# Moving the gates and factors of one attention chunk from the end of the first FFN group into the front and its sixth unit

### Which function is being tuned?

```python
h = layernorm(x)
q, k, v = h @ Wq, h @ Wk, h @ Wv
beta  = sigmoid(h @ Wb + bb)
delta = softplus(h @ Wd + bd)
# over t:  S = beta_t[:, None] * S + delta_t[:, None] * (k_t v_t^T);  o_t = q_t S
x = x + o @ Wo
h = layernorm(x)
quantize = lambda w: clip(round(w / (mean(abs(w)) + 1e-8)), -1, 1)
x = x + (sigmoid(h @ quantize(w1).T) * (h @ quantize(w2).T)) @ quantize(w3).T
```

### What does the change do?

`GATED` is 4. The exponentials of chunk 4 move from unit 11 of group 0 into the front, where the ninth absolute sum stood, and that sum moves behind `vcopy(6)`. VectorE's gates of chunk 4 move from unit 11 to the end of unit 5; GpSimd's gates and factors of chunk 4 move from behind the group into its unit 3, behind the rounding. The exponentials of chunk 5 move from unit 12 to unit 11. Chunk 4's temporaries lie in the last tiles of `w3T`, and the transposing transfer into tile 8 waits for them.

```diff
--- before.py
+++ after.py
@@ -135,6 +135,12 @@
         u2_kept = nat[1][:, 3 * H:3 * H + 2 * HP].rearrange("p (s n) -> p s n", s=2)
         u3_kept = nat[1][:, 3 * H + 2 * HP:3 * H + 3 * HP]
         scratch_front = [Scratch(w3T_flat[:, 8 * P * n:8 * P * (n + 1)]) for n in range(2)]
+        scratch_early = Scratch(w3T_flat[:, 14 * P:22 * P])
+        scratch_early.sp = w3T_flat[:, 16 * P:18 * P].rearrange("p (a n) -> p a n", a=2)
+        scratch_early.e_b = store[:, GATED, 3 * P:4 * P]
+        (scratch_early.e_d, scratch_early.z_pos, scratch_early.z_ln, scratch_early.u_1) = (
+            w3T_flat[:, n * P:(n + 1) * P] for n in range(18, 22))
+        scratch_early.z_abs = scratch_early.e_d
         scratch_late = [Scratch(w_nat[:, WN + at:WN + at + 8 * P]) for at in (XS_AT[2][1], T_END)]
 
         bank = [pb(f"ffn{n}") for n in range(3)]
@@ -244,7 +250,7 @@
             return tmk[:, c % 2, at:at + 4 * n]
 
         def scratch(c):
-            return (scratch_front if c < GATED else scratch_late)[c % 2]
+            return scratch_early if c == GATED else (scratch_front if c < GATED else scratch_late)[c % 2]
 
         def turned(c):
 
@@ -311,10 +317,11 @@
         W3_AT = {4: (0, 1), 5: (2, 3), 6: (4, 5, 6), 7: (7, 8), 8: (9, 10)}
         R12_AT = {0: (7,), 1: (8,)}
         R12_POOL, R3_POOL = (9, 10), range(2 * DT)
-        EXPS_AT = {11: (4,), 12: (5,), 13: (6,)}
+        EXPS_AT = {11: (5,), 13: (6,)}
         T_AT = {5: (3,), 6: (2,), 8: (4,), HT + 2: (1,)}
         GATES_AT = {12: (5,)}
         LATE_GATES = (1, 6)
+        EARLY_AT = 5
         R3_CUT = (0, 5 * P, H)
 
         def tile(c, b):
@@ -516,6 +523,8 @@
                 sp_.wait_ge(quantised3, j + 1)
                 if j == 0:
                     sp_.wait_ge(stored, GATED)
+                if j == 8:
+                    sp_.wait_ge(stored, GATED + 1)
                 sp_.dma_start_transpose(w3T[:, j, :].rearrange("p (t n) -> p t n", t=DT), q3[:, j % QS, :]
                                         ).then_inc(w3_in[j % QS], 16)
 
@@ -735,8 +744,8 @@
                         round12(j)
                     for k in R3_POOL:
                         round3(k)
-            gates(4)
-            fetch(4)
+                    gates(GATED)
+                    fetch(GATED)
             gates(5)
             fetch(5)
 
@@ -819,7 +828,7 @@
             def exps(c):
                 s = scratch(c)
                 act.wait_ge(z_copied, c + 1)
-                if c > 1:
+                if c > 1 and c != GATED:
                     act.wait_ge(stored, c - 1)
                 nc.scalar.activation(s.z_abs, kept(c, 2, 3), ACT.Abs, bias=bias[:, 1:2])
                 link(nc.scalar.activation(s.e_b, kept(c, 3, 4), ACT.Exp, scale=-1.0, bias=bias[:, 0:1]))
@@ -937,7 +946,7 @@
             evacuate_T(5)
             absum(7)
             vcopy(4)
-            absum(8)
+            exps(4)
             apply(6)
             zcopy(5)
             evacuate_T(6)
@@ -949,6 +958,7 @@
             zcopy(6)
             attn("xhi", 1)
             vcopy(6)
+            absum(8)
             sign12(1)
             zcopy(7)
             vcopy(7)
@@ -1421,8 +1431,6 @@
                     if u >= HT:
                         for s, c in DVE_AT.get((g, u), ()):
                             attn(s, c)
-                        if u == HT:
-                            gates(4)
                         if u != HT + 2:
                             add_out(g, u - HT)
                     if u > HT:
@@ -1437,6 +1445,8 @@
                     if g == 0:
                         for j in R12_AT.get(u, ()):
                             round12(j)
+                        if u == EARLY_AT:
+                            gates(GATED)
                         if u == 1:
                             steps(1)
```

### What did one profiled run look like?

How to read it: one execution, slowest core, us unless ns; L and a number is a source line. 1 busy time by engine, 2 the same in 40 slices (tenths; PEclk the granted TensorE clock), 3 DMA queues, 4 the chain that set the end, 5 groups by cost and what they waited for, 6 DMA issues and landing times.

```text
span 311.0 us, 7350 instructions
## 1 busy us (share of the span) xinstructions
PE 304.1 (98%) x2604; PEld 216.7 (70%) x2604; DVE 254.7 (82%) x555; ACT 186.3 (60%) x414; POOL 183.0 (59%) x424
## 2 busy tenths in 40 slices
PE   7999899999999999999999999999999999999996
PEld 5999669974545444478788644788876448888885
DVE  6889889899989999999788979497677845459985
ACT  3678896979886463636556444365655405776450
POOL 7298705489990486995475896753467302755400
PEclk9999999999999999999999999999999999999999
DMA  7999910575874407530000049100000790000003
GB/s 188 381 386 393 404 45 2 67 137 104 136 104 84 70 13 139 101 120 2 2 4 1 2 89 214 70 2 2 3 2 0 109 231 34 3 0 2 3 0 135
DMA packets 55412, 29.43 MB, mean 95 GB/s; under 512 B 46800, under 2 KB 48336, under 8 KB 55376
## 3 DMA queue, kind: packets, MB, share of 16 engines
q1 hardware_dynamic: 55056, 28.97, 36.9%
q10 hardware_dynamic: 320, 0.00, 0.1%
HBM read 13.89 MB, written 4.19 MB: 58 GB/s over the span
## 4 chain that ended last, share of the span: by engine, by line
PE 69%; DVE 16%; POOL 7%; issue 5%; ACT 2%; DVEq 0%; POOLq 0%; ACTq 0%
PE ffn L1885 23%; PE pd L1885 8%; PE ffn L1771 7%; PE pd L1800 6%; PE ffn L1800 6%; PE lev L1693 3%; PE lev L1814 3%; DVE X L1204 2%; PE ffn L1603 2%; PE pd L1628 2%; PE lev L1651 2%; DVE sc L1266 2%; DVE abs_part L1177 1%; PE oc L1814 1%; PE oc L1677 1%
## 5 line engine op out<-in xcount | busy, mean ns | idle before, releaser
L1885 PE MATMUL ffn<-w_nat,w12T 128*128 128x256 f16 x468 | 63.7, 273 | 0.2 <-DVE q L1450 0.2
L1885 PEld LDWEIGHTS ffn<-w_nat,w12T 128*128 128x128 f16 x468 | 45.0, 98 | 10.7 <-issue 2.6
L696 POOL TENSOR_TENSOR xnT<-xnT,q 128x256 f32<-128x256 f32 x28 | 21.9, 781 | 37.3 <-ACT xnT L1029 25.1
L1771 PE MATMUL ffn<-w_nat,w12T 128*128 128x512 f16 x176 | 39.3, 379 | 0.3 <-DMA w_nat<-x_all 0.2
L1800 PE MATMUL ffn<-w3T,w_nat 128*128 128x512 f16 x176 | 38.6, 379 | 0.0
L1885 PE MATMUL ffn<-w_nat 128*128 128x256 f16 x216 | 32.5, 273 | 0.0
L1800 PEld LDWEIGHTS ffn<-w3T,w_nat 128*128 128x128 f16 x176 | 17.2, 98 | 20.7 <-issue 0.6
L1771 PEld LDWEIGHTS ffn<-w_nat,w12T 128*128 128x128 f16 x176 | 16.8, 98 | 21.1 <-issue 1.9
L1450 DVE SCALAR_TENSOR_TENSOR q<-ffn,w_nat 128x256 f32<-128x256 f32 x33 | 14.0, 423 | 17.4 <-PE ffn L1885 17.1
L1885 PE MATMUL pd<-w_nat 128*128 128x256 f16 x180 | 27.0, 273 | 0.0
L1603 PE MATMUL ffn<-xnT,w_proj 128*128 128x256 f32 x112 | 25.8, 383 | 0.0
(11 more groups left out here) (243 smaller groups left out, 716.2 us busy)
## 6 DMA issues: line engine op xcount, KB each, us to landing
x_sb<-in_L_attn_x_dram SPq DMA_DIRECT2D x16, 256.0 KB, 7.3
out_dram<-x_sb SPq DMA_DIRECT2D x15, 256.0 KB, 2.6
w_nat<-in_L_ffn_w_dram SPq DMA_DIRECT2D x2, 1536.0 KB, 13.0
w_nat<-in_L_ffn_w_dram SPq DMA_DIRECT2D x2, 1408.0 KB, 14.4
w_nat<-in_L_ffn_w_dram SPq DMA_DIRECT2D x2, 1280.0 KB, 14.0
w_proj<-in_L_attn_Wv_dram SPq DMA_DIRECT2D x1, 256.0 KB, 5.1
wo<-in_L_attn_Wo_dram SPq DMA_DIRECT2D x1, 256.0 KB, 13.7
out_dram<-x_sb SPq DMA_DIRECT2D x2, 128.0 KB, 1.7
```

The costliest lines, as they stand in the source:

```text
L696: nc.gpsimd.tensor_tensor(hid_f32(g, u)[:, HP:2 * HP], sig[:, u % 2, HP:2 * HP], up[:, u % 2, HP:2 * HP], ALU.mult).then_inc(pool_hid, 1)
L1771: done = nc.tensor.matmul(bank[n % 3][:, :], w12T[:, a * DT + t, u * P:(u + 1) * P], xT(g)[:, part, t, :], start=t == 0 and part == 0, sto ...
L1885: done = nc.tensor.matmul(out[:, 0:HP], weights[:, t, u * P:(u + 1) * P], tokens[:, part, t, :], start=first and t == 0 and part == 0, sto ...
```

### What were the times without the change?

| | us |
|---|---|
| median of 3 runs (lowest, highest) | 313.2 (312.98, 313.56) |
| profiled execution | 312.81 |
| its span | 311.0 |
| PE / DVE / ACT / POOL busy | 304.1 / 254.7 / 186.3 / 183.0 |
| PE busy in 80:100, 100:120, 120:140, 140:160 | 20.00, 19.96, 19.56, 20.00 |
| DVE busy in 60:80, 80:100, 100:120, 120:140 | 19.39, 18.07, 19.37, 17.97 |
| ACT idle before the sign at 64.03, for DVE | 1.82 |
| chunk 4: exponentials on ACT | 117.75 to 119.22 |
| chunk 4: gates on DVE (L1169 to L1171) | 120.40 to 121.71 |
| chunk 4: gates and factors on POOL | 122.66 to 131.86 |
| chunk 2, 3: second norm on POOL (L579 to L585) | 101.93 to 105.57, 120.56 to 122.68 |
| first weight sum on DVE (unit 5, L1384) | 97.41 to 99.03 |

### Did it help?

The edit cost 0.72% of the run time.

The changed kernel takes 315.47 us (median of 6 runs, 315.06 to 316.63) against 313.29 us before in the same runs (312.98 to 313.56). The ratio is 1.0072, with a 95% interval of 1.006 to 1.0084: slower by 2.2 us.

What follows compares the result with a forecast made beforehand. TensorE was taken to bound the kernel, its FFN matmuls following each other from unit 3 of the first group. 2.1 us delay minus 0.44 us given back made 1.7 us: 314.9 us, between 313.7 and 316.4; slower 0.83.

Steps and rivals of the forecast that it cites:

- the front would stay as it is: Front: four exponentials (1.47 us) replace one absolute sum (1.5 us), which moves into ScalarE's 1.82 us wait; no change in time.
- VectorE had 0.15 us to spare and the gates alone would cost 1.2 us: Sixth unit: 1.31 us of gates on VectorE against 0.15 us slack at the ninth hidden product; about 1.2 us alone.
- GpSimd's order costs more than VectorE's work: GpSimd's queue: 8.4 us of chunk 4's gates and factors ahead of chunk 2's second norm, ready near 109.8, not 105.57.
- the delay would be 2.1 us: Ninth unit's bank: free near 111.4 after the late norm, so TensorE comes 2.1 us later than before.
- 0.44 us come back at chunk 4's level matmuls: Chunk 4's level matmuls: their 0.44 us wait for a chain that waited for the factors is given back.
- The way to the other side: Ninth unit: faster small operations absorb the delay, leaving only 0.44 us gained, 312.8 us; faster by over 0.2% 0.07, within 0.2% 0.10.

### Why was the prediction right, and where it was short?

The main cause, shown: the norm that VectorE needs next from GpSimd, chunk 2's second, now stands behind chunk 4's gates and factors, and these could only start when VectorE had begun its own part of the gates. The norm's result came at 110.33 us instead of 105.57, VectorE could normalise only then, the bank of the ninth unit came free late, and the gate matmuls of the eleventh unit started 2.70 us later, counted from the level matmuls ahead of them. With chunk 4's factors alone put back on GpSimd the kernel took 314.05 us against 313.4 us before, ratio 1.0021 instead of 1.0072. With nothing moved and only that norm made to wait until about the same time, the same matmuls started 2.42 us late, and the kernel took 316.61 us against 313.3 us (315.60 us in the one execution in which TensorE's clock did not fall). With GpSimd's order kept as in the change but VectorE's gates one unit earlier, so that the norm was ready in time, it took 313.86 us.

- That the front would stay as it is: right by the traces. The first FFN matmuls start at 67.40 instead of 67.26 us, and as much (49.26 against 49.12 us at ScalarE's copy of chunk 4's values) lay between the two executions before the moved exponentials ran. The absolute sum at 62.23 fell into ScalarE's wait, which shrank from 1.82 to 0.47 us. It was not run alone; a kernel with this part of the change, with VectorE's gates one unit earlier and GpSimd's part behind the norm, took 313.33 us against 313.2 us.
- That VectorE had 0.15 us to spare and the gates alone would cost 1.2 us: right in kind, but the room was not there. Three instructions of this shape, added to the kernel before and used by nobody, cost 1.64 us (ratio 1.0052, 1.0037 to 1.0067), and their trace has the eleventh unit 1.43 us late. The 0.15 us between the ninth hidden product's end and the start of TensorE were taken for slack. They are the handover: where TensorE does wait for that product, it also starts 0.15 us behind it. Another 0.2 us lie in VectorE's chain ahead of the added work, which took 3.88 us instead of 3.67; why is not shown.
- That GpSimd's order costs more than VectorE's work: right. The two delays lie over each other instead of adding up: 1.43 us alone and 2.42 us alone, 2.70 us together. The 0.28 us between 2.42 and 2.70 are the time by which the norm was ready later in the changed kernel.
- That the delay would be 2.1 us: this is the term that was mis-sized, by 0.6 us. All durations of it held: gates and factors 8.42 us (8.4 forecast), the norm 2.10 (2.1), from the start of the normalising to the end of the hidden product 1.60 (1.6). For the 8.42 us this is partly luck, as the single instructions came out otherwise: the product of 64 columns and the copy behind it took 1.00 and 1.30 us in the kernel before and 0.29 and 0.24 us in the changed one, and the product of 32 columns 0.24 and 1.67 us. The start did not hold. GpSimd was taken to go on at 99.2 and went on at 99.85. Of these 0.65 us, 0.14 lie in the trace from its start on and are no loss; 0.3 are VectorE, whose gates began late because its chain before them took 3.93 us instead of 3.67 (nearly as in the kernel with only VectorE's work added, so GpSimd's moved work is not the reason; the reason stays open); and 0.2 are the handover, since GpSimd's instruction starts 0.38 us after the start of the VectorE instruction that releases it, not when that one ends. TensorE then starts 0.15 us after the product has ended, which the forecast also left out.
- That 0.44 us come back at chunk 4's level matmuls, which no longer wait for a chain: right. The wait is gone in the changed kernel's trace, but there TensorE was 1.55 us later by a fallen clock, and behind the same fall it is gone in the kernel with only the norm late, too. At a clock of 1.00 the wait is gone, and 0.52 us of the delay with it, when VectorE's gates stand one unit earlier and also when the factors are put back; with only VectorE's work added it stays (0.42 us). 2.70 minus 0.44 are 2.26 us; 2.2 us were measured, 1.7 were forecast, and 315.47 us lie inside 313.7 to 316.4.
- Not foreseen was what the wait can do to TensorE's clock. In one of six executions the granted clock fell from 1.00 to 0.65 and 0.50, half of 2.4 GHz, for some 4 us behind a wait of 1.85 us, and the eleventh unit took 5.30 instead of 3.61 us. The median does not hold it. The Trainium skill, "TensorE: Matmul & The Clock Gate", section "What's actually happening", says that the array has two clock states, 1.2 and 2.4 GHz, and that how busy TensorE has lately been chooses between them; this trace agrees, with the halved clock (0.50) right behind the wait and 1.00 again from 116 on.

The way to the other side, that the delay would be absorbed, did not come. Behind the eleventh unit TensorE works without a gap to the end of the group, and the only thing that could take any of it up is the wait of 0.44 us at chunk 4's level matmuls.

### What carries over to other kernels?

Work moved to an engine that is idle at that time can still cost, by what stands behind it in that engine's list: follow the next result that another engine waits for, here a norm of 2 us behind 8.4 us of gates and factors that first had to wait for VectorE. Price such a move from the time at which its last input is ready, with the handover between engines in it, and expect two delays that end in the same wait to cost about the longer one (here 2.70 us for 1.43 and 2.42). A short gap between a result and the instruction that uses it may be a handover and no room to spare. To see whether the order or the work is to blame, put one call back, and delay the suspected result in the untouched kernel.

### What did the runs show of the hardware?

A wait of TensorE can cost more than its length, and not in every execution. With 1.85 us of it in front of the eleventh unit (in the profiled execution) the clock fell in one of six executions, with 2.45 us in three of four; in both profiles the unit's 16 matmuls took 5.30 us at a granted clock of about half, 1.7 us more. In the four kernels whose waits were 0.5 to 0.7 us each, the profiled execution has a clock of 1.00 in this stretch.

VectorE and GpSimd lengthen each other's operations. In the changed kernel GpSimd's product of 32 columns took 1.67 us at 103.39, while VectorE's weight sum ran from 103.37 for 1.59 us, and 0.24 us for the same product in the front, at 67.70. VectorE's chain of seven products took 4.0 us beside GpSimd's gates and factors and 3.2 us beside an idle GpSimd. The Trainium skill, "SBUF — State Buffer", section "Who interferes with whom", says that an instruction of VectorE with two inputs in SBUF and one of GpSimd that reads SBUF contend, that the ports they share are an exclusive lock, and that the order of issue decides which of them blocks; the pair at 103.37 agrees with it, as GpSimd's instruction ends 0.1 us behind VectorE's.
